# Halving the last expert, embedding by row groups, and writing out each engine's attention order in a one-core vision-transformer kernel

### What does this kernel compute?

```python
x = patches @ W.T + b ; class token in front            # 544 x 128, K = 768
# layer 0: retention (8 heads, complex 16x16 per head, decay mask), then a dense mixture
x = x + retention(layernorm(x))
t = layernorm(x)
shared = sum over 2 experts of gelu(t @ sw1.T) @ sw2.T          # 128 -> 512 -> 128
routed = sum over 8 experts of cw[:, e] * (gelu(t @ rw1[e].T) @ rw2[e].T)   # cw: top 2 of a softmax
x = x + shared + routed
# layer 1: talking-heads attention (8 heads of 64), then a mixture of 32 experts with capacity 43
q, k, v = split(layernorm(x) @ w_qkv)
attn = th2 @ softmax(th1 @ (q k^T / 8))                 # mixing over heads before and after
x = x + (attn v) @ w_out + b_out
x = x + moe(layernorm(x))                               # top 2 of 32, relu, weights normalised
```

### Which lines change?

Patches are laid out by row group; the patch weights and group 0 come in one load (`front`), bias and class token are added by VectorE when it evicts a group, and each group is embedded, normalised and transposed on its own. The retention projections, and queries and keys, are cut after two groups (238 and 306 columns) instead of in halves. The high parts of the first two experts' weights move from GpSimd to ScalarE. The last expert (`LAST` = 9) is computed by halves of the tokens, its down projections alternate with those of expert 8, and groups 0 and 1 are joined before the second half ends. The attention loop becomes an explicit list on each of TensorE, ScalarE and VectorE. The eight broadcasts of the routing rows, which were issued together, are spread between the expert loads. Some waits for loads move to their first use, fillers move, and the lists of the mixture of layer 1 are reordered. The kept pieces below leave out constants, tile order and the reordered tails.

```diff
+LAST = EA - 1
+JOIN_BANKS = (2, 5, 0, 1, 3)
+QK_BANKS = (4, 6, 7)
+QK_PARTS = (0, 2 * GT, T)
+TURN_BANK = (5, 0, None, 0)
+FILL_BANK = (7, None, None, None)
 VG_BANKS = (4, 5, 6, 7, 7)
 RSQRT_SEED = 0x5F3759DF
-V_BANKS = (4, 7, 3, 6)
+V_BANKS = (2, 5, 3, 6, 4)
...
+def last_up_bank(k):
+    return UP_BANKS[up_turn(LAST, k) % 3] + (k // 3) % 2
+def down_bank(e, a):
+    return 6 + (a if e < LAST - 1 else e - LAST + 1)
+def down_earlier(e, a):
+    return (e - 1, a) if e < LAST - 1 else (e - 1, 0) if e == LAST - 1 and a == 0 else (LAST - 2, 1) if a == 0 else (e, 0)
+def down_at(e, a):
+    return 2 * e + a if e < LAST - 1 else 2 * (LAST - 1) + (e - LAST + 1) + 2 * a
...
-            load("patch_w", patch_w[:], dram["patch_w"])
-            for c in range(KC):
-                sp.dma_start(patchesT[:, c, :], dram["patchesT"][:, c, :]).then_inc(patches_loaded[c], 16)
-            load("ident", ident[:], dram["ident"])
+            load("front", front[:], dram["front"])
+            for g in range(1, G):
+                own = slice(KC * (g - 1) * GT, KC * ((g - 1) * GT + rows(g)))
+                sp.dma_start(patchesT[:, own], dram["patchesT"][:, own]).then_inc(patches_loaded[g - 1], 16)
+                if g == 1:
+                    load("ident", ident[:], dram["ident"])
...
-                    sp.wait_ge(rowsT_ready, 2)
-                    sp.dma_start(w_spill, w_rowsT[0:ER, :]).then_inc(w_spilled, 16)
-                    sp.wait_ge(w_spilled, 16)
-                    for x in range(ER):
-                        sp.dma_start(w_all[:, x, :], w_spill[x, :].partition_broadcast(128)
...
+            load_w1(2)
+            load_w1(3)
+            load_w1(4)
+            load_w2(2)
+            load_w2(3)
+            rows_spill()
+            rows_spread(0)
+            rows_spread(1)
+            load_w2(4)
+            rows_spread(2)
+            load_w1(5)
+            load_w1(6)
+            load_w2(5)
+            rows_spread(3)
+            rows_spread(4)
+            load_w1(7)
+            rows_spread(5)
+            load_w2(6)
+            rows_spread(6)
+            load_w2(7)
+            load_w1(8)
+            load_w1(9)
+            rows_spread(7)
+            load_w2(8)
+            load_w2(9)
...
+            def weights_high(e, part):
+                if part == 0:
+                    act.wait_ge(w1_loaded[e], 16)
+                    nc.scalar.copy(w1_hi[e][:], w1_slot[e][:]).then_inc(w1_hi_ready, 1)
+                else:
+                    act.wait_ge(w2_loaded[e], 16)
+                    nc.scalar.copy(w2_hi[e][:], w2_slot[e][:]).then_inc(w2_hi_ready, 1)
...
+            turn_out(0, range(0, 1))
+            turn_out(0, range(1, 2))
+            turn_out(0, range(2, 3))
+            turn_out(0, range(3, 4))
             project_out(0, 0)
+            weights_high(0, 0)
+            turn_out(0, range(4, 5))
             project_out(2, 0)
             project_out(4, 0)
-            values_out0(0)
-            sigmoids(0)
             project_out(0, 1)
             project_out(1, 1)
...
+            def last_gelu(a, c):
+                k = 4 * a + c
+                act.wait_ge(up_done, LAST * FC + k + 1)
+                half = ps[:, last_up_bank(k), 0:HALF]
+                nc.scalar.activation(half, half, ACT.Gelu,
+                                     bias=b1_cols[:, LAST * FC + c:LAST * FC + c + 1]).then_inc(hid_ready, 1)
+            def last_high(a, c):
+                k = 4 * a + c
+                act.wait_ge(hid_ready, LAST * FC + k + 1)
+                nc.scalar.copy(hid_hi[:, LAST % 2, c, a * HALF:(a + 1) * HALF],
+                               ps[:, last_up_bank(k), 0:HALF]).then_inc(hid_hi_ready, 1)
...
+            exp_table()
+            joined_out(0)
+            joined_out(1)
+            qk_evict(0, 0)
+            qk_evict(1, 0)
+            qk_evict(2, 0)
+            qk_evict(3, 0)
+            qk_evict(4, 0)
+            qk_evict(5, 0)
+            qk_evict(6, 0)
+            joined_out(2)
+            joined_out(3)
+            joined_out(4)
+            qk_evict(7, 0)
...
+            attn_out(4, 1)
             turn_out(3, range(0, 1))
+            attended(4)
             turn_out(3, range(1, 2))
             turn_out(3, range(2, 3))
-            x_high()
             turn_out(3, range(3, 4))
             turn_out(3, range(4, 5))
+            x_high()
...
-                return nc.vector.tensor_copy(h[0:rows(g), g, :], ps[0:rows(g), g, 0:D])
-            layernorm(0, embedded)
-            here(dve, "decay", "sign")
-            for u in (1, 3, 5):
+                n = rows(g)
+                if g == 0:
+                    here(dve, "embed_bias")
+                nc.vector.tensor_tensor(h[0:n, g, :], ps[0:n, g, 0:D], embed_bias[0:n, :],
+                                        ALU.add).then_inc(h_joined, 1)
+                stats(0, g)
...
+            last_low(0, 0)
+            last_low(0, 1)
+            combine0(8, 0)
+            last_low(0, 2)
+            last_low(0, 3)
+            last_low(1, 0)
+            last_low(1, 1)
+            last_low(1, 2)
+            combine0(9, 0)
+            last_low(1, 3)
+            experts_joined(0)
+            third_variance(0)
+            experts_joined(1)
+            third_variance(1)
+            combine0(8, 1)
+            normalise(2, 0)
+            normalise(2, 1)
+            combine0(9, 1)
+            bias_out(0)
+            experts_joined(2)
+            experts_joined(3)
+            third_variance(2)
+            third_variance(3)
+            experts_joined(4)
+            third_variance(4)
+            normalise(2, 2)
+            normalise(2, 3)
+            normalise(2, 4)
+            bias_out(1)
+            mask_dots(0)
+            values_out(0)
+            bias_out(2)
+            values_out(1)
...
+            def embed(g):
+                n = rows(g)
+                if g == 0:
+                    here(pe, "front")
+                else:
+                    pe.wait_ge(patches_loaded[g - 1], 16)
+                for c in range(KC):
+                    if g == 0:
+                        patch = front[:, FRONT + c * GT:FRONT + (c + 1) * GT]
+                    else:
+                        at = KC * (g - 1) * GT + c * n
+                        patch = patchesT[:, at:at + n]
+                    last = mm(ps[0:n, g, 0:D], patch, front[:, c * D:(c + 1) * D], c == 0, c == KC - 1)
+                last.then_inc(embed_done, 1)
...
+            embed(0)
+            embed(1)
+            embed(2)
+            tokens_first(0)
+            embed(3)
+            tokens_first(1)
+            embed(4)
+            tokens_first(2)
+            project_in(0, 0)
+            project_in(1, 0)
+            tokens_first(3)
+            project_in(2, 0)
+            project_in(3, 0)
+            project_in(4, 0)
+            project_in(5, 0)
+            tokens_first(4)
+            values_gates(0)
             project_in(0, 1)
+            scores(0)
...
+            retention_out(0)
             turn_z(1)
-            retention_out(0)
             retain(4)
             retention_out(1)
+            fill(2, 3)
+            fill(2, 3)
             centre(4)
             turn_z(2)
             retention_out(2)
+            fill(5, 3)
             turn_z(3)
+            fill(3, 3)
+            fill(2, 3)
             retention_out(3)
             tokens_in(0)
+            tokens_in(1)
             turn_z(4)
+            fill(2, 3)
             retention_out(4)
-            tokens_in(1)
             logits(1, 0, 6, gate_w)
             logits(1, 1, 6, gate_w)
+            fill(2, 3)
+            fill(2, 3)
             tokens_in(2)
+            tokens_in(3)
             logits(1, 2, 6, gate_w)
-            tokens_in(3)
             tokens_in(4)
+            fill(1, 3)
             logits(1, 3, 6, gate_w)
...
+            def last_up(a, c):
+                k = 4 * a + c
+                if k == 0:
+                    pe.wait_ge(w1_split, LAST + 1)
+                if k < 3:
+                    pe.wait_ge(hid_lo_ready, LAST * FC + k - 2)
+                elif k >= 6:
+                    pe.wait_ge(hid_lo_ready, LAST * FC + k - 5)
+                for i, (w, x) in enumerate(((w1_hi, xT_hi), (w1_lo, xT_hi), (w1_hi, xT_lo))):
+                    last = mm(ps[:, last_up_bank(k), 0:HALF], w[LAST % 2][:, c * 128:(c + 1) * 128],
+                              x[:, a * HALF:(a + 1) * HALF], i == 0, i == 2)
+                last.then_inc(up_done, 1)
...
+            def turn_acc(g):
+
+                pe.wait_ge(down_used, 2 * (EA - NS + 1) - (2 if g < 2 else 0))
-            fill(10, 7)
-            turn_tokens(2)
...
-            for i in range(G + 3):
-                if i < G:
-                    mix(i)
-                if i == 0:
-                    values(3)
-                    values(4)
-                if 0 <= i - 1 < G:
-                    turn_probs(i - 1)
-                if i == G + 2:
-
```

(238 more changed lines are left out.)

569 lines of the change are left out of this document (316 added, 253 removed).

### What does the profiler show before the change?

How to read it: one execution, slowest core, us unless ns; L and a number is a source line. 1 busy time by engine, 2 the same in 40 slices (tenths; PEclk the granted TensorE clock), 3 DMA queues, 4 the chain that set the end, 5 groups by cost and what they waited for, 6 DMA issues and landing times.

```text
span 233.7 us, 4346 instructions
## 1 busy us (share of the span) xinstructions
PE 209.7 (90%) x1629; PEld 169.4 (72%) x1629; DVE 142.1 (61%) x417; ACT 100.4 (43%) x239; POOL 95.0 (41%) x115
## 2 busy tenths in 40 slices
PE   6999999747899999999998998979987759989984
PEld 3976676525798999999997565779986536967663
DVE  0044468566574377777788604766674279974774
ACT  2002625313786677778873272013344302653311
POOL 7009975871127767777950400000001230004760
PEclk9997999995799999999999999999999958999998
DMA  6999560000012842221000691000000000012111
GB/s 226 226 249 275 112 188 0 4 1 0 0 49 75 340 151 91 90 93 45 0 3 0 213 432 76 0 3 0 1 3 0 1 3 0 0 48 58 42 44 49
DMA packets 11439, 18.65 MB, mean 80 GB/s; under 512 B 3554, under 2 KB 5862, under 8 KB 11163
## 3 DMA queue, kind: packets, MB, share of 16 engines
q1 hardware_dynamic: 10282, 17.49, 22.8%
q0 software_dynamic: 1136, 0.88, 2.6%
HBM read 17.73 MB, written 0.82 MB: 79 GB/s over the span
## 4 chain that ended last, share of the span: by engine, by line
PE 82%; DVE 6%; ACT 5%; issue 2%; DMA 1%; POOL 1%; SPq 0%; DVEq 0%; ACTq 0%
PE ps L1542 78%; PE ps L1552 2%; DMA patchesT<-in_patchesT 1%; PE ps L1903 1%; ACT attnT L819 1%; POOL gn_rstd L533 1%; DVE top_i L1311 1%; DVE dots_m L1242 1%; ACT aoT L825 0%; DVE ymoe L1461 0%; DVE top L1310 0%; ACT xT_hi L692 0%; DVE bn L933 0%; PE ps L1672 0%; DVE mv L937 0%
## 5 line engine op out<-in xcount | busy, mean ns | idle before, releaser
L485 POOL TENSOR_TENSOR ln_rstd<-ln_var,minus_half 119x1 f32<-119x1 f32 x20 | 11.1, 561 | 75.9 <-DVE ln_var L941 75.7
L1093 DVE TENSOR_TENSOR hid_lo<-ps,hid_hi 128x544 fp32r<-128x544 f32 x40 | 27.4, 720 | 19.2 <-ACT hid_hi L751 19.2
L745 ACT ACTIVATE ps<-ps,b_cols 128x544 f32<-128x544 f32 x40 | 27.6, 689 | 14.3 <-PE ps L1542 13.5
L1542 PE MATMUL ps<-hid_hi,w_hi 128*128 128x272 f32 x80 | 23.3, 292 | 0.0
L1542 PE MATMUL ps<-hid_lo,w_hi 128*128 128x272 f32 x80 | 23.2, 290 | 0.0
L1542 PE MATMUL ps<-hid_hi,w_lo 128*128 128x272 f32 x80 | 23.0, 288 | 0.0
L751 ACT CAST hid_hi<-ps 128x544 fp32r<-128x544 f32 x40 | 22.9, 618 | 0.2
L1542 PE MATMUL ps<-filler 128*128 128x512 bf16 x62 | 20.7, 459 | 1.5 <-DVE filler L1006 1.5
L615 POOL DMA_INDIRECT rows_back<-o_spill,row_index x10 | 11.2, 1125 | 26.2 <-DMA o_spill<-o_rows 23.4
L1542 PE MATMUL ps<-xT_hi,w_hi 128*128 128x272 f32 x80 | 19.1, 322 | 1.4 <-DVE hid_lo L1093 1.3
L500 POOL TENSOR_TENSOR w_hi<-w_slot,one 128x512 fp32r<-128x512 f32 x10 | 10.9, 1087 | 15.7 <-PE ps L1542 15.7
(11 more groups left out here) (233 smaller groups left out, 471.8 us busy)
## 6 DMA issues: line engine op xcount, KB each, us to landing
w_slot<-in_w SPq DMA_DIRECT2D x20, 256.0 KB, 3.0
m<-in_m SPq DMA_DIRECT2D x2, 2048.0 KB, 10.6
w_all<-w_spill SPq DMA_DIRECT2D x8, 272.0 KB, 5.5
patchesT<-in_patchesT SPq DMA_DIRECT2D x6, 272.0 KB, 5.6
w_qkv<-in_w_qkv SPq DMA_DIRECT2D x1, 768.0 KB, 11.8
o_spill<-o_rows SPq DMA_DIRECT2D x2, 256.0 KB
decay<-in_decay SPq DMA_DIRECT2D x1, 442.5 KB
patch_w<-in_patch_w SPq DMA_DIRECT2D x1, 384.0 KB, 3.3
```

The lines of the kernel that those rows point to most:

```text
L485: nc.gpsimd.tensor_tensor(ln_rstd[:, g:g + 1], ln_var[:, g:g + 1], minus_half[:], ALU.pow).then_inc(rstd_ready, 1)
L745: nc.scalar.activation(chunk, chunk, ACT.Gelu, bias=b1_cols[:, e * FC + c:e * FC + c + 1]).then_inc(hid_ready, 1)
L1093: nc.vector.tensor_tensor(halves(hid_lo[:, e % 2, c, :]), ps[:, up_bank(e, c):up_bank(e, c) + 2, 0:HALF], halves(hid_hi[:, e % 2, c, :].bi ...
L1542: return nc.tensor.matmul(out_, lhsT, rhs, start=first, stop=last)
```

### How fast was the old version?

| | |
|---|---|
| time, median of 3 runs | 233.27 us (233.0 to 235.97) |
| the profiled execution's own time; its span | 235.5 us; 233.7 us |
| mean granted TensorE clock | 0.953 |
| busy: TensorE, its weight loads | 209.7 us (90%), 169.4 us (72%) |
| busy: VectorE, ScalarE, GpSimd | 142.1 us (61%), 100.4 us (43%), 95.0 us (41%) |
| chain that ended last: TensorE, VectorE, ScalarE | 82%, 6%, 5% |
| bytes moved | 18.65 MB, mean 80 GB/s |

### What did the forecast say?

The prediction took the kernel as bound by TensorE's ordered list nearly throughout, with gains only at joints between stages: 233.3 - 4 - 1.5 - 4 - 2.5 = 221.3 us. It forecast 221.5 us, range 214.5 to 228.

### Did it help?

Change in run time: -4.6%.

The changed kernel takes 224.34 us (median of 4 runs, 222.83 to 226.88) against 234.62 us (4 runs, 233.0 to 236.01): ratio 0.9543, 95% interval 0.9422 to 0.9664, faster. The ratio is of the means of the fast runs; the run of 226.88 us counts as slow and is not in it. The profiled execution took 222.83 us with a span of 221.0 us; the one before 235.5 and 233.7.

The account below looks back on a forecast made before the run.

Parts of the forecast that it names:

- The experts are saturated: Ten experts: TensorE busy 61.70 of 61.80 us at full clock, so halving the last saves nothing inside that stretch.
- Front, 4 us: Embedding: row-group order starts the projection near 16.5 instead of 21.7 us; ScalarE's waits may return a microsecond; 4 us saved.
- Retention tail, 1.5 us: Retention tail of 18.00 us: added fillers fit the idle 6.6 us; better clock and earlier vector work save about 1.5 us.
- Join, 4 us: Last expert to query projection, 6.70 us: two groups normalise under the last down projections, their queries run early; 4 us saved.
- Attention and routing, 2.5 us: Attention and routing: moving the 0.7 us cast out of the way, and fillers, save perhaps 2.5 us in all.
- The clock as rival: Whole kernel, rival in the experiments: the gain is TensorE's mean clock, 0.953 to 0.992, ratio 0.961; no chance given.
- The way to the other side: Joints: ScalarE stalls on expert weights queued behind front loads; finer half-evictions and fillers hold TensorE; about 239 us, slower 0.04.

### Why was the prediction right, and which of its terms were off?

The prediction was 221.5 us (214.5 to 228), faster; the change measured 224.34 against 234.62 us. The main cause of the gain: the time between stages in which TensorE is saturated became shorter, by four parts of which none is dominant. With the old embedding order, a whole last expert with a serial join, the attention's loop order and the earlier number of fillers all put back, the kernel took 233.21 us, a ratio of 0.989 to the kernel before instead of 0.954. In the traces the old embedding order cost 2.5 to 3.4 us up to the first scores, the serial join with a whole expert 2.2 us (79.29 against 77.07 us from the first down projection to the first head mixing, both at full clock) and the loop order 1.7 us; taking the added fillers out cost 1.8 to 3.0 us by the times, but only 0.5 to 1.9 us by the stretches that they bear on. The rest of the change (the routing rows' broadcasts between the expert loads, high parts of two experts' weights on ScalarE, the cut after two groups, the reordered last mixture) carries about 1% together by the ratio (0.4 to 1.8), 3.3 to 4.3 us at equal mean clocks, and was not taken apart; the reordered last mixture saved nothing in the traces (31.18 us before, 31.35 after, both at full clock).

That the sum of 12 us came near is in part luck: it lies between the 10.3 us of the medians and the 12.7 us of the profiles, and its terms err both ways.

- **The experts are saturated, so halving saves nothing inside them.** Right. TensorE was busy for 61.68 of 62.45 us there, and halving lengthened the stretch by 1.9 us at full clock (61.70 against 59.84): about 0.8 us of waits for VectorE and 0.9 us of transposes and fillers now stand among the matmuls.
- **Front, 4 us.** The start of the projection was right for the profile after (16.5 expected, 16.38 measured, 21.70 before), but in part by luck. I counted eight fillers between the transposes as gone, and the trace after still shows two behind each transposed group; and I took 0.166 us for an embedding record where it took 0.12 to 0.13 (12 in 1.47 to 1.57 us). The two errors work against each other. Where the patches landed later, the same front started the projection at 17.15 to 17.94 us. With the old embedding order alone put back the projection started at 20.93 us and the first scores at 24.71 instead of 21.31 to 22.25, so 2.5 to 3.4 us and not 4; the time rose to 225.02 us, 1.8 us at the same mean clock. In the profile after 0.4 us of the lead is spent before the first scores: ScalarE waited 1.80 us for an expert's weights with the last group's copy behind it, the give-back that I had priced at a microsecond; TensorE shows 0.35 us of it as a wait.
- **Retention tail, 1.5 us.** It gave 1.0 us. Without the added fillers it took 31.24 instead of 30.85 us, so they give 0.4 us although the clock there went from 0.85 to 1.00: TensorE's matmuls are only 49% of the chain of work from 39 us on, and most of the rest is work of VectorE, ScalarE and GpSimd. Nor does the warm start of the experts help much: the stretch from the first up projection to the first down projection went only from 7.94 to 7.44 us at a granted clock of 0.90 (6.8 us in two profiles at full clock). TensorE waits there 1.7 us for VectorE's low parts, 1.3 before.
- **Join, 4 us.** The size was nearly right, the split was not. First down projection to first head mixing went from 80.73 us to 77.81 with some lower clock inside it, and to 77.07 in a profile at full clock: 2.9 to 3.7 us. I gave it to the halving; that alone is worth 0.9 us (78.00 with a whole last expert, at full clock), normalising and projecting two groups ahead of the other three 1.3 us, and the remaining 1.4 us were not taken apart; the cut of the queries and their finer evictions are in it.
- **Attention and routing, 2.5 us.** They gave 2.4 + 0.75 + 0.3 us, a microsecond more. The lists' order is worth 1.7 us of it, mostly in shorter waits for the masked scores and the transposed attention weights. The added fillers, which I had counted on in the routing, gave almost nothing there: without them the stretch to the first rank matmul took 6.54 us (6.55 with them) and the next 8.58 (8.43).
- **The clock as rival.** The ratio of the mean clocks (0.961) nearly equals that of the times, and this is a coincidence: with the added fillers taken out the mean clock was 0.954, that of the kernel before, and the kernel took 226.15 us against 236.07. Its profiled span is 3.0 us longer than after's, but 0.9 us of that are patches that landed later and 1.5 us a stretch at low clock in the last mixture that the last section tells of. What the fillers give is 0.4 us in the tail, 0.15 us in the routing and, where the experts run at full clock, up to 1.35 us at their start (8.15 us without the fillers, 6.80 in a profile at full clock).

The way to the other side (ScalarE's list stalling TensorE at each joint) did not come: the waits that ScalarE and VectorE cause on TensorE's matmuls are under 2 us a cause over the span.

### What carries over to other kernels?

Where one engine is saturated inside the stages, look for time between them, and cut both traces at the same instructions: a table of stretches shows what busy shares and a mean clock hide. Starting the next stage on the first finished groups pays at a joint (1.3 us here) even when splitting the tile in front of it costs two thirds of what it saves. A matching ratio of mean clocks is no proof; take the fillers out and see. Nor do equal mean clocks make two executions alike: look in which stretches the lower clock lies before you price a part by the total time.

### What did the runs show of the hardware?

The granted clock drops inside busy stretches in some executions and not in others. Seven profiles have the new order of the last mixture. Three of them ran it at full clock in 31.35 to 31.40 us, four with a drop in it in 32.86 to 32.89 us. The kernel with fewer fillers is one of the four; it shows a granted clock of 0.57 over 4 us in which TensorE was busy throughout. Cut into half microseconds, the clock is 0.50 (1.2 GHz) in each from 204.67 to 207.67 us and back at 1.00 from 208.17 us on:

```profile
200.17:204.17 4.00, 3.96 (x24) 2.62 (x23) 2.67 (x7) 1.62 (x8) 2.96 (x3) 1.00 0.12 20
204.17:208.17 4.00, 4.00 (x26) 2.80 (x26) 1.43 (x5) 0.96 (x2) 3.09 (x4) 0.57 0.16 42
```

The same 8 us of the kernel with the old front, at full clock:

```profile
200.75:204.75 4.00, 3.96 (x24) 2.61 (x23) 2.67 (x7) 1.62 (x8) 3.39 (x3) 1.00 0.13 23
204.75:208.75 4.00, 4.00 (x36) 2.74 (x36) 2.23 (x7) 1.04 (x2) 3.08 (x4) 1.00 0.17 43
```

In the 4 us ahead of the drop TensorE was busy for 3.96 us in both, and its busy time and that of VectorE and ScalarE are the same to 0.01 us. A drop costs 1.5 us here, about the step of 1.2 to 2.0 us between executions of one kernel with mean clocks of 0.992 and 0.985. The Trainium skill, "TensorE: Matmul & The Clock Gate", Part 1, says that the gate has two levels, and that the moment at which it acts isn't tied to the kernel's start, so that the same kernel differs from run to run. The rows here agree with the two levels, 1.00 and 0.50 in the short windows, and with the difference from run to run, mean clocks of 0.992, 0.985 and 0.977 in four executions of the changed kernel; what the moment is tied to, they don't show. What sets off a drop inside busy work isn't shown here.
